# Two graph blocks: the bias of v as a matmul, first self values on VectorE, layer norms on ScalarE, and a new order of work

**Profile.** One profiled execution on the slowest core, in us unless ns is written; L12 is line 12 of the kernel. 1 busy time (PEld: TensorE's weight loads), 2 busy tenths in 40 slices (PEclk: granted clock), 3 DMA queues, 4 the chain that ended last, 5 costly groups with the idle time before them and its releaser, 6 DMA issues.

```text
span 2745.4 us, 94663 instructions
## 1 busy us (share of the span) xinstructions
PE 2635.4 (96%) x29184; PEld 1815.0 (66%) x29184; DVE 2611.7 (95%) x9926; ACT 2008.1 (73%) x7623; POOL 1310.9 (48%) x1686
## 2 busy tenths in 40 slices
PE   1999999999999999999999999999999999999995
PEld 0566666666666666666666666666666666666663
DVE  6799999999999999999999999999999999999994
ACT  5477777777777777777777777777777777777775
POOL 1255455455455445454454454454454454454543
PEclk9999999999999999999999999999999999999997
DMA  4365555555455555455455455455555455555553
GB/s 132 62 110 118 109 109 118 107 111 117 106 113 117 105 112 119 103 116 115 104 115 116 106 116 113 106 115 113 106 118 111 107 120 109 107 119 110 106 111 73
DMA packets 917516, 301.99 MB, mean 110 GB/s; under 512 B 830563, under 2 KB 917478, under 8 KB 917478
## 3 DMA queue, kind: packets, MB, share of 16 engines
q1 hardware_dynamic: 916758, 301.51, 51.9%
q10 hardware_dynamic: 720, 0.01, 0.0%
HBM read 74.86 MB, written 25.17 MB: 36 GB/s over the span
## 4 chain that ended last, share of the span: by engine, by line
PE 94%; DVE 2%; issue 2%; DMA 1%; SPq 0%; POOL 0%; ACT 0%; DVEq 0%; POOLq 0%; ACTq 0%
PE bank L1174 26%; PE bank L1176 26%; PE bank L1175 26%; PE bank L1211 12%; PE bank L1237 3%; DVE k_lo L914 1%; PE bank L1204 1%; PE bank L1191 1%; DMA wm_raw<-in_w_mha 0%; DMA hT<-h_split 0%; DMA oT<-o_split 0%; POOL prob_hl L512 0%; DMA pT<-prob_hl 0%; DVE bounds L750 0%; SPq L398 0%
## 5 line engine op out<-in xcount | busy, mean ns | idle before, releaser
L1174 PE MATMUL bank<-wd_hi,hT 128*128 128x384 f16 x2304 | 754.7, 328 | 53.8 <-DMA hT<-h_split 53.8
L512 POOL TENSOR_TENSOR prob_hl<-prob,prob_hl 128x384 f16<-128x384 f32 x512 | 540.8, 1056 | 497.7 <-ACT prob_hl L664 497.4
L1175 PE MATMUL bank<-wd_lo,hT 128*128 128x384 f16 x2304 | 753.5, 327 | 0.0
L1176 PE MATMUL bank<-wd_hi,hT 128*128 128x384 f16 x2304 | 753.3, 327 | 0.0
L621 ACT ACTIVATE prob<-score_neg,shifted_top 128x128 f32<-128x128 f32 x1536 | 499.2, 388 | 112.5 <-DVE shifted_top L880 112.5
L933 DVE CUSTOM_DVE_ANT_0 score_neg<-bank,adj_s,scl 128x128 f32<-128x128 f32 x1536 | 454.3, 344 | 2.8 <-issue 2.5
L631 ACT ACTIVATE score_junk<-score_neg 128x128 f32<-128x128 f32 x1536 | 450.3, 297 | 0.0
L1174 PE MATMUL bank<-hT,wm_hi 128*128 128x128 f16 x2304 | 394.9, 220 | 0.0
L1175 PE MATMUL bank<-hT,wm_hi 128*128 128x128 f16 x2304 | 394.8, 220 | 0.0
L1176 PE MATMUL bank<-hT,wm_lo 128*128 128x128 f16 x2304 | 394.7, 220 | 0.0
L476 POOL TENSOR_TENSOR rstd<-var,half_neg 128x1 f32<-128x1 f32 x256 | 158.2, 618 | 492.1 <-DVE var L776 492.1
(11 more groups left out here) (164 smaller groups left out, 7271.7 us busy)
## 6 DMA issues: line engine op xcount, KB each, us to landing
x_in<-in_x SPq DMA_DIRECT2D x128, 192.0 KB, 2.5
x_res<-in_x SPq DMA_DIRECT2D x128, 192.0 KB, 2.7
out<-out_sb SPq DMA_DIRECT2D x128, 192.0 KB, 2.0
adj_in<-in_adj_turned SPq DMA_DIRECT2D x128, 64.5 KB, 2.0
adj_late<-in_adj SPq DMA_DIRECT2D x128, 64.0 KB
pT<-prob_hl SPq DMA_TRANSPOSE x512, 2.9
hT<-h_split SPq DMA_TRANSPOSE x384, 2.7
wd_raw<-in_w_digcn SPq DMA_DIRECT2D x6, 576.0 KB, 8.4
```

Source lines behind the costliest of these rows:

```text
L512: pool.tensor_tensor(prob_hl[:, r, 1], prob[:, r], prob_hl[:, r, 0], ALU.subtract).then_inc(prob_lo_made[r], 1)
L1174: pe.matmul(out_ap, a_hi, b_hi, start=first, stop=False)
L1175: pe.matmul(out_ap, a_hi, b_lo, start=False, stop=False)
L1176: return pe.matmul(out_ap, a_lo, b_hi, start=False, stop=last)
```

**Timings so far.**

| | before |
|---|---|
| median of 3 runs | 2743.86 us (2743.74 to 2744.74) |
| profiled execution | 2747.11 us, its span 2745.4 us |
| TensorE (PE) busy | 2635.4 us, 96%, 29184 matmuls |
| TensorE weight load (PEld) busy | 1815.0 us, 66% |
| VectorE (DVE) busy | 2611.7 us, 95%, 9926 instructions |
| ScalarE (ACT) busy | 2008.1 us, 73%, 7623 instructions |
| GpSimd (POOL) busy | 1310.9 us, 48%, 1686 instructions |
| chain of work that ended last | PE 94%, DVE 2%, issue 2%, DMA 1% |
| mean granted TensorE clock | 0.989 of full |

**Reference program.**

```python
h = maximum(layernorm(x), 0)
for l in range(2):                                # first block
    u = h @ h.T / sqrt(384)
    delta = softmax(u) * adj
    attn = delta / (delta.sum(-1) + 1e-10)
    hl, hs, hr = h @ wl.T + bl, h @ ws.T + bs, h @ wr.T + br
    ctx = (attn * upper) @ hl + diag(attn) * hs + (attn * lower) @ hr
    h = relu((ctx - mean) / sqrt(var + 1e-12) * g + beta)
x = x + h
h = maximum(layernorm(x), 0)
q, k, v = h @ Wq.T, h @ Wk.T, h @ Wv.T + bv       # second block, 12 heads of 32
a = q @ k.T * 384 ** -0.5 + adj                   # rows of zeros are masked out
x = x + (softmax(a) @ v) @ Wo.T + bo
```

**Modification.**

- The bias of v, which VectorE added while it copied v from PSUM to SBUF, is now a matmul (`v_bias`) of 32 rows by 384 columns that writes the bank of v ahead of its projection; it uses the fourth group of 32 rows, next to the three that the biases of the second layer use. VectorE's copy `v_sb` is gone: ScalarE makes `v_hi` from PSUM, and VectorE makes `v_lo` from PSUM (GpSimd made it from SBUF).
- The self values of the first layer were copied by ScalarE and given their bias by GpSimd. VectorE now does both in one instruction.
- The two layer norms of the blocks' inputs (`normalise`) were one VectorE instruction each. ScalarE now does each, and VectorE makes their one-column bias (`scaled_mean`).
- The order of work in `step` is written anew on all five engines, with other PSUM banks for the stages; some stages now run in another step than before (the first layer's attention one step later, the heads' exponentials and the residual one step earlier).

```diff
-        u_ps = [banks[0][:, 0:128], banks[5][:, 0:128]]
-        expT_ps = banks[3][:, 0:128]
-        val_ps = [(banks[2], banks[7], banks[5]), (banks[1], banks[2], banks[6])]
-        ctx_ps = [banks[5], banks[1]]
-        q_ps, k_ps, v_ps = banks[7], banks[4], banks[5]
-        s_ps = [banks[7], banks[4], banks[0], banks[3]]
-        pv_ps = banks[6][:, 0:H * (HD + 1)]
-        wo_ps = banks[4][:, 0:D]
+        u_ps = [banks[1][:, 0:128], banks[2][:, 0:128]]
+        expT_ps = banks[7][:, 0:128]
+        val_ps = [(banks[0], banks[0], banks[4]), (banks[5], banks[7], banks[1])]
+        ctx_ps = [banks[6], banks[2]]
+        q_ps, k_ps, v_ps = banks[4], banks[1], banks[3]
+        s_ps = [banks[0], banks[6], banks[2], banks[4]]
+        pv_ps = banks[0][:, 0:H * (HD + 1)]
+        wo_ps = banks[7][:, 0:D]
...
-            def self_bias(l, g):
-
-                pool.wait_ge(self_copied[l], g.done())
-                if g.back(1).begun():
-                    pool.wait_ge(ctx_made[l], g.back(1).done())
-                pool.tensor_tensor(self_val[l][:, :], self_raw[:, :], bias0_b[:, SELF, :], ALU.add).then_inc(self_made, 1)
...
+            def normalise(src, s, h, made, g):
+
+                act.wait_ge(mean_scaled[s // 3], g.done())
+                if g.back(1).begun():
+                    act.wait_ge(hT_lo_made[h], g.back(1).done())
+                act.activation(h_nat[h][:, :], src, ACT.Relu, bias=mean_scaled_neg[:, s // 3:s // 3 + 1],
+                               scale=rstd[s][:, :]).then_inc(made, 1)
...
-            def normalise(src, s, h, made, g):
+            def scaled_mean(s, normalised, g):
 
                 dve.wait_ge(rstd_made[s], g.done())
                 if g.back(1).begun():
-                    dve.wait_ge(hT_lo_made[h], g.back(1).done())
-                dve.tensor_scalar(h_nat[h][:, :], src, mean_var[s][:, 0:1], rstd[s][:, :], ALU.subtract,
-                                  ALU.mult).then_inc(made, 1)
+                    dve.wait_ge(normalised, g.back(1).done())
+                dve.tensor_scalar(mean_scaled_neg[:, s // 3:s // 3 + 1], mean_var[s][:, 0:1], rstd[s][:, :], -1.0, ALU.mult,
+                                  ALU.mult).then_inc(mean_scaled[s // 3], 1)
...
+            def self_copy(l, g):
+                dve.wait_ge(val_done[l][SELF], g.done())
+                dve.scalar_tensor_tensor(self_val[l][:, :], val_ps[l][SELF][:, 0:D], VAL_SCALE, bias0_b[:, SELF, :], ALU.mult,
+                                         ALU.add).then_inc(self_copied[l], 1)
...
-            def v_biased(g):
-                dve.wait_ge(v_done, g.done())
-                if g.back(1).begun():
-                    dve.wait_ge(v_lo_made, g.back(1).done())
-                dve.scalar_tensor_tensor(v_sb[:, :], v_ps[:, 0:D], VAL_SCALE, bv_b[:, :], ALU.mult,
-                                         ALU.add).then_inc(v_made, 1)
+            def v_lo_of(g):
+                dve.wait_ge(v_hi_made, g.done())
+                dve.scalar_tensor_tensor(v_lo[:, :, 0:HD], v_ps[:, 0:D].rearrange("p (h d) -> p h d", h=H), VAL_SCALE,
+                                         v_hi[:, :, 0:HD], ALU.mult, ALU.subtract).then_inc(v_lo_made, 1)
...
+            def v_bias(g):
+
+                if g.first():
+                    pe.wait_ge(bias_ready, 16 * 4)
+                pe.matmul(v_ps[:, 0:D], bias_one[96:128, :], bias_hi[96:128, :], start=True, stop=False)
```

More of the change, by code:

```diff
@@ L175, in two_gnn_blocks @@
         squares = [sb(f"squares{l}", [128, 1]) for l in range(L)]
-        square_junk = sb("square_junk", [128, D + 2])
+        square_junk = [sb(f"square_junk{l}", [128, D + 2]) for l in range(L)]
         sides = [sb(f"sides{l}", [128, 2, 128]) for l in range(L)]
         val = [sb(f"val{l}", [128, 2, D + 2]) for l in range(L)]
-        self_raw = sb("self_raw", [128, D])
         self_val = [sb(f"self_val{l}", [128, D]) for l in range(L)]
@@ L406, in _ @@
                 sp.dma_start(bias_rows[32 * w:32 * w + 1, :], b_digcn[1, w:w + 1, :]).then_inc(bias_in, 16)
-            for dst, src in small + [(bv_b[:, :], bv), (bo_b[:, :], bo)]:
+            sp.dma_start(bias_rows[96:97, :], bv.rearrange("(a e) -> a e", a=1)).then_inc(bias_in, 16)
+            for dst, src in small + [(bo_b[:, :], bo)]:
                 sp.dma_start(dst, src.partition_broadcast(128)).then_inc(small_in, 16)
@@ L432, in step @@
                 if g1.exists():
-                    turn_h(1, val_done[1][SELF], g1)
+                    load_adj_again(g1)
+                if g5.exists():
+                    turn_o(g5)
+                if t.exists():
+                    if not t.first():
+                        turn_h(0, val_done[0][SELF], t)
+                if g4.exists():
+                    turn_probs(2, g4)
+                    turn_probs(3, g4)
+                    turn_probs(1, g4)
                 if g2.exists():
                     load_x_again(g2)
+                if g1.exists():
+                    turn_h(1, val_done[1][RIGHT], g1)
                 if g4.exists():
@@ L439, in step @@
                     store(g5)
-            turn_h(0, val_done[0][RIGHT], Graph(0, 0, B - 1))
+            turn_h(0, val_done[0][SELF], Graph(0, 0, B - 1))
             sp.wait_ge(bias_split, 1)
-            for w in range(3):
+            for w in range(4):
                 sp.dma_start(bias_hi[32 * w + 1:32 * w + 2, :], bias_lo[32 * w:32 * w + 1, :]).then_inc(bias_ready, 16)
@@ L513, in probs_lo @@
                                   ALU.subtract).then_inc(prob_lo_made[r], 1)
-            def v_lo_of(g):
-                pool.wait_ge(v_hi_made, g.done())
-                if g.back(1).begun():
-                    pool.wait_ge(pv_done, g.back(1).done())
-                pool.tensor_tensor(v_lo[:, :, 0:HD], v_sb[:, :].rearrange("p (h d) -> p h d", h=H),
-                                   v_hi[:, :, 0:HD], ALU.subtract).then_inc(v_lo_made, 1)
             def step(t):
                 g1, g2, g3, g4 = t.back(1), t.back(2), t.back(3), t.back(4)
-                if g4.exists():
-                    residual_and_bias(g4)
+                if g3.exists():
+                    rstd_of(3, g3, res_step[3])
+                    scale_adj(g3)
                 if t.exists():
@@ L672, in v_hi_of @@
             def v_hi_of(g):
-                act.wait_ge(v_made, g.done())
+                act.wait_ge(v_done, g.done())
                 if g.back(1).begun():
                     act.wait_ge(pv_done, g.back(1).done())
-                act.activation(v_hi[:, :, 0:HD], v_sb[:, :].rearrange("p (h d) -> p h d", h=H), ACT.Copy).then_inc(v_hi_made, 1)
+                act.activation(v_hi[:, :, 0:HD], v_ps[:, 0:D].rearrange("p (h d) -> p h d", h=H), ACT.Copy,
+                               scale=VAL_SCALE).then_inc(v_hi_made, 1)
             def step(t):
                 g1, g2, g3, g4, g5 = t.back(1), t.back(2), t.back(3), t.back(4), t.back(5)
+                if g2.exists():
+                    side_values(1, 0, g2)
+                if g3.exists():
+                    normalise(x1[:, :], 3, 2, res_step[4], g3)
+                if g2.exists():
+                    graph_exp(1, g2)
+                if g4.exists():
+                    v_hi_of(g4)
+                if g2.exists():
+                    self_copy(1, g2)
+                if g3.exists():
+                    h_hi_of(2, res_step[4], g3)
+                if g4.exists():
+                    probs_hi(3, g4)
+                if g5.exists():
+                    o_hi_of(g5)
                 if t.exists():
+                    if not t.first():
+                        normalise(x_in[:, t.parity, :], 0, 0, ln0_step[3], t)
                     if not t.first():
@@ L684, in step @@
                     side_values(1, 1, g2)
-                    graph_exp(1, g2)
                 if g4.exists():
[L687 to L693, removed]
+                    probs_hi(2, g4)
+                    head_exps(1, g4)
+                    score_sums(2, g4)
+                if g1.exists():
+                    squares_of(0, g1)
@@ L716, in step @@
-                if g3.exists():
[L717 to L726, removed]
+                if t.exists():
+                    graph_exp(0, t)
+                if g3.exists():
+                    head_exps(3, g3)
+                    head_exps(0, g3)
+                    head_exps(2, g3)
@@ L981, in step @@
                 g1, g2, g3, g4, g5 = t.back(1), t.back(2), t.back(3), t.back(4), t.back(5)
+                if g4.exists():
+                    head_scores(1, g4)
+                if g3.exists():
+                    scaled_mean(3, res_step[4], g3)
+                if g1.exists():
+                    side_values(0, 1, g1)
                 if t.exists():
@@ L989, in step @@
                         mean_var_of(0, ln0_step[0], ln0_step[1], t)
+                    if not t.first():
+                        outer_var(0, ln0_step[1], ln0_step[2], t)
+                if g5.exists():
```

(178 more changed lines are left out.)

239 lines of the change are left out of this document (61 added, 178 removed).

**Effect.** Run time stayed within half a per cent, up by 0.31%.

The changed kernel is slower, by a third of a per cent: 2752.46 us median (2749.56 to 2753.56, 7 runs) against 2743.86 us (2740.20 to 2744.97, 7 runs), a ratio of 1.0031 with a 95% interval of 1.0020 to 1.0043.

A forecast was written before the change was run, and what follows sets the result against it. TensorE bounds, VectorE close behind: 0.3 to 0.4 us of wait won, less 0.16 us bias matmul and 0 to 0.2 us switch, net 0.2 us a step, 128 times: 25 us, to 2718 us, range 2675 to 2765.

The forecast's parts named there:

- So about 0.4 us of each step is lost there: Head scores start 0.57 us after bias matmuls needing 0.16 us, waiting for k_lo; 0.3 to 0.4 us a step expected back.
- The second switch between 128-row and 32-row matmuls: On TensorE, the new order adds another change between matmuls of 32 and 128 rows, put at 0 to 0.2 us.
- The wait goes: About 2.1 us of matmuls instead of 1.6 before the head scores should remove most of their wait for k_lo.
- The bias matmul costs 0.16 us of columns on the path: On TensorE, the new matmul for the bias of v adds 0.16 us of columns.
- VectorE's sum of moved work is near zero: Two 475 ns norms go; a 544 ns copy and two one-column instructions of some 200 ns come; v_lo replaces v_sb.
- Up to 0.5 us a step from less contention with GpSimd: GpSimd loses two 1.0 us instructions a graph, so VectorE's are drawn out less often, giving VectorE up to 0.5 us.
- The strongest way to the other side: VectorE releases banks later, the wait moves elsewhere, v's bias costs 0.16 to 0.35 us: 2775 us; chance of slower 0.28.

**Why the prediction was wrong.**

Forecast was a gain of 25 us, to 2718 us; measured was a loss of 8.6 us, 0.31%.

The main cause: the new order does rid TensorE of its one wait, but it pays more in matmul time than that wait was worth. By the starts of TensorE's matmuls, a step gives up 0.23 us of waiting for k_lo (the low part of k, made by VectorE, for which the head scores waited) and 0.09 us at other seams (0.05 us on the way into the first 32-row matmuls, which now stand behind fp16 and not fp32 ones, and 0.04 us at the transpose of the exponentials). It takes on 0.15 us for the bias matmul of v and 0.21 us for a second stretch of 32-row matmuls. That is 0.04 us more, and the steps measured 20.58 us against 20.54 us. Two runs show the costs. Without the bias matmul of v the changed kernel took 2732.58 us, 19.9 us less, with a step 0.153 us shorter. With the two stretches made one, and one exponential on ScalarE moved forward so that no wait took their place, it took 2713.0 us, 39 us less than the changed kernel's 2752.46 us and 1.2% less than the kernel before, with a step 0.29 us shorter.

The forecast was 0.2 us a step won, and 0.04 us was lost. Of the 0.24 us between them, 0.12 us is the wait, about 0.21 us is the second switch, and 0.09 us at other seams, which the forecast did not have, goes the other way. So two terms of the sum failed. Point by point:

- **"So about 0.4 us of each step is lost there", and 0.3 to 0.4 us a step to be won: this step failed.** The reading was of one step, and a long one. In the next step the head scores start 0.02 us behind the biases. The steps alternate. Every second one loses about 0.41 us, the others nothing or 0.12 us, and the mean loss is 0.23 us. The list of waits of the kernel before said so: 17.7 us in 65 waits over 128 steps, so that in half of the steps none showed.
- **The second switch between 128-row and 32-row matmuls, 0 to 0.2 us: this term failed in the sum.** It is 0.10 us into 32-row matmuls and 0.11 us out, 0.21 us, just beyond the upper edge. And the net did not use the range given: 0.35 us less 0.16 us for the bias matmul leaves 0.19 us, so 0.2 us of gain has the switch at about nothing. With the middle of each range the sum gives 0.09 us, some 12 us in all; with 0.23 us for the wait as well it gives about zero. The trace of the kernel before had the price: behind fp32 matmuls its 32-row matmuls start 0.15 us later than the pace, and 0.11 us are lost behind them.
- **The wait goes: right.** TensorE is busy for 600.00 of 600 us and the list of its waits has nothing between 300 and 2500 us.
- **The bias matmul costs 0.16 us of columns on the path: right**, 0.153 us by the run without it.
- **VectorE's sum of moved work is near zero: right. Up to 0.5 us a step from less contention with GpSimd: too small**, as VectorE's busy time fell by 1.7 us a step (587 to 538 us of 600), and its instructions that had been drawn out are at their short times now (sides 915 to 420 ns). The part of this room that was tested was worth nothing, as TensorE is saturated: with the layer norms put back on VectorE, 0.45 us a step, the changed kernel took 2751.69 us, the same.
- **The strongest way to the other side, a wait that moves elsewhere: not what happened.** No wait came; the kernel is slower for the matmuls alone. It did come in three of the runs that moved single items: the kernel before with q_lo and k_lo made earlier took 2775.47 us, with the norms on ScalarE 2797.72 us, and the changed kernel with its two stretches merged but the exponential left late took 2840.5 us. That the first of these is near the 2775 us named for this way is chance: it is another kernel and another wait.

What stays open: how the kernel before would run with its order kept and its wait gone. Both attempts made new waits. By the shortest steps, 20.3 us, it would be some 30 us faster than it is (an estimate), but no run reached that. Also open are some 5 us between the two medians' difference (8.6 us) and that of the two profiled spans (3.2 us): the profiled execution of before lay 3.3 us above its kernel's median and that of the changed kernel 2.1 us below its own, and what the other executions did in each step can't be seen.

**What to carry to other kernels.**

Read a wait from several consecutive steps (here 0.41 us was read and 0.23 us was true), or divide its total by the number of steps, before it goes into a sum: a software pipeline can alternate between a step with the wait and one without. When the limiting engine has no gap left, count its own work start to start: an order that removes a wait and adds a matmul or a change of tiling pays for it in every step. Keep small-row matmuls in one stretch, so that what is late in one row group runs beside the other groups' work (the bias of v cost 0.15 us in a stretch without the other biases and 0.08 us with them), and look at which evictor the merged stretch will then wait for: the same edit took 2840.5 us with a ScalarE instruction late and 2713.0 us with it early.

**What the runs showed of the hardware.**

- A change between 128-row and 32-row fp16 matmuls costs 0.10 us going in, at both stretches of the changed kernel, and 0.11 us coming out, in both kernels. Behind the fp32 matmuls of the kernel before the way in is 0.15 us (1.45 us for four where 1.30 us stand elsewhere).
- 32-row matmuls overlap by row group, in program order: three biases of 384 columns in groups 0 to 2 and a head score in group 3 started 0.02 us apart, but in the changed kernel a 384-column matmul in one group put that group's head scores, and the end of the stretch, 0.15 us behind (0.77 us in place of 0.61).
- VectorE and GpSimd draw each other out, and who starts first decides. In the kernel before, the same VectorE instruction took 1.12 us when GpSimd's v_lo had started 0.05 us ahead of it, and 0.41 us when it started 0.03 us ahead of GpSimd's, which then took 1.13 us in place of 0.89. These are the starts, GpSimd first and then VectorE, in the timelines of a long and of a short step:

```profile
1501.67 0.89 POOL L519 TENSOR_TENSOR v_lo<-v_sb,v_hi 128x384 f16<-128x384 f32 x1 [0.60 <-ACT v_hi L676]
...
1522.49 1.13 POOL L519 TENSOR_TENSOR v_lo<-v_sb,v_hi 128x384 f16<-128x384 f32 x1 [0.69 <-ACT v_hi L676]
```

```profile
1501.72 1.12 DVE L826 TENSOR_TENSOR sides<-e_u,side_adj 128x256 f32<-128x256 f32 x1
...
1522.46 0.41 DVE L826 TENSOR_TENSOR sides<-e_u,side_adj 128x256 f32<-128x256 f32 x1
```

Over 88 steps of the kernel before, the 22 in which this instruction took 0.41 us had no wait in front of the head scores, and the 66 in which it took 1.11 us or more had one, with a stretch of 0.89 to 1.20 us in place of 0.77. So this contention goes together with the alternation; that it causes it was not tested by a run. The Trainium skill, SBUF — State Buffer, section Who interferes with whom, has a VectorE instruction with two inputs in SBUF, as this one, contend with a GpSimd instruction that reads SBUF, and says that "Issue order, not op shape, decides who blocks"; this trace agrees, with 1.12 against 0.41 us.
